# Conditioned transformer block on eight cores: root seeded by Ln and Exp, q and k turned inside q/k/v, maxima in their own banks, splits reordered

**Profile.** One profiled execution on the slowest core, in us unless ns is written; L12 is line 12 of the kernel. 1 busy time (PEld: TensorE's weight loads), 2 busy tenths in 40 slices (PEclk: granted clock), 3 DMA queues, 4 the chain that ended last, 5 costly groups with the idle time before them and its releaser, 6 DMA issues.

```text
span 139.3 us, 3115 instructions; the slowest of 8 cores (134.6 to 139.3 us)
## 1 busy us (share of the span) xinstructions
PE 118.7 (85%) x1004; PEld 95.1 (68%) x1004; DVE 82.5 (59%) x195; ACT 74.0 (53%) x125; POOL 49.7 (36%) x67
## 2 busy tenths in 40 slices
PE   3901999897799999997894999999699999999990
PEld 3801899676789866674341376737598999989980
DVE  2139369987889788968799554265632656140023
ACT  2100167038289984565894339776673358535530
POOL 4016039310417007999993000010025082354420
PEclk9995569999999999999997579999999999999999
DMA  1799999200595400000000000000000000020002
GB/s 19 177 192 267 243 204 180 67 5 0 169 362 200 158 16 2 0 2 0 7 0 0 2 5 2 0 0 5 2 2 0 5 0 0 5 85 0 0 0 85
DMA packets 5324, 8.59 MB, mean 62 GB/s; under 512 B 1167, under 2 KB 3515, under 8 KB 5310
## 3 DMA queue, kind: packets, MB, share of 16 engines
q1 hardware_dynamic: 4868, 8.38, 23.2%
q10 hardware_dynamic: 442, 0.03, 0.3%
HBM read 7.79 MB, written 0.59 MB: 60 GB/s over the span
## 4 chain that ended last, share of the span: by engine, by line
PE 69%; DVE 9%; DMA 8%; issue 6%; ACT 4%; DVEq 1%; SPq 1%; ACTq 0%
DMA wm<-in_L_cond_w_mod 8%; PE ps_a L409 6%; PE ps_c L284 4%; PE ps_a L284 4%; PE ps_a L463 3%; PE ps_d L463 3%; DVE max_parts L981 2%; PE ps_b L284 2%; PE ps_b L533 2%; DVE neg_max L966 2%; PE ps_d L533 2%; PE ps_d L540 2%; PE ps_b L534 2%; PE ps_b L540 2%; PE ps_d L511 2%
## 5 line engine op out<-in xcount | busy, mean ns | idle before, releaser
L966 DVE TENSOR_REDUCE neg_max<-ps_a 128x2 f32<-128x512 f32 x32 | 21.4, 687 | 6.2 <-PE ps_a L409 5.4
L1151 POOL TENSOR_TENSOR g_lo<-squares,g_hi 128x256 fp32r<-128x256 f32 x17 | 12.8, 755 | 21.5 <-ACT g_hi L750 21.1
L284 PE MATMUL ps_b<-ident 128*128 128x128 f32 x100 | 16.7, 332 | 2.4 <-POOL ident L1161 2.4
L284 PEld LDWEIGHTS ps_b<-ident 128*128 128x128 f32 x100 | 15.6, 243 | 3.7 <-issue 3.6
L1128 POOL TENSOR_TENSOR rstd<-var_eps,neg_half 128x2 f32<-128x2 f32 x4 | 2.8, 693 | 34.1 <-DVE var_eps L859 34.1
L409 PE MATMUL ps_a<-kT,qT 54*128 54x256 f16 x64 | 12.2, 293 | 2.4 <-DVE neg_max L966 2.2
L1154 POOL TENSOR_TENSOR w_lo<-w_raw,w_hi 128x864 fp32r<-128x864 f32 (+1 forms) x5 | 11.3, 2276 | 0.4 <-POOL wp_c L1205 0.2
L726 ACT ACTIVATE probs<-ps_c,score_scale 128x1024 f32<-128x1024 f32 x8 | 8.9, 1113 | 2.9 <-PE ps_c L449 2.9
L726 ACT ACTIVATE probs<-ps_b,score_scale 128x1024 f32<-128x1024 f32 x8 | 8.9, 1114 | 2.2 <-PE ps_b L449 2.1
L409 PEld LDWEIGHTS ps_a<-kT,qT 54*128 54x128 f16 x64 | 3.9, 97 | 8.6 <-issue 6.7
L284 PE MATMUL ps_c<-ident 128*128 128x128 f32 x48 | 8.5, 300 | 0.0
(11 more groups left out here) (242 smaller groups left out, 332.1 us busy)
## 6 DMA issues: line engine op xcount, KB each, us to landing
wm<-in_L_cond_w_mod SPq DMA_DIRECT2D x1, 1296.0 KB, 18.6
w_raw<-in_L_cond_w SPq DMA_DIRECT2D x1, 1296.0 KB, 10.4
w_raw<-in_L_cond_w SPq DMA_DIRECT2D x1, 1152.0 KB, 7.1
wq_raw<-in_L_cond_w_qkv SPq DMA_DIRECT2D x3, 288.0 KB, 11.0
wm<-in_L_cond_w_mod SPq DMA_DIRECT2D x1, 648.0 KB
res<-in_x SPq DMA_DIRECT2D x2, 288.0 KB, 10.2
gates<-gates_scratch SPq DMA_DIRECT2D x2, 288.0 KB, 3.4
out_x<-gated SPq DMA_DIRECT2D x4, 144.0 KB, 1.8
```

Source lines behind the costliest of these rows:

```text
L284: pe.matmul(dst[:, 0:P], ident[:, :], ident[:, :], start=True, stop=True)
L966: dve.tensor_reduce(neg_max[s][:, quad // 2, qt, parity, j:j + 2], ps_a[:, BANK * parity:BANK * (parity + 1)].rearrange("p (j n) -> p j n" ...
L1151: pool.tensor_tensor(g_lo[s][:, m, :], g_full[:, n % G_BUFS, :], g_hi[s][:, m, :].bitcast(F32), ALU.subtract).then_inc(g_lo_kept, 1)
```

**Timings so far.**

| | before |
|---|---|
| runs, us | 142.03, 147.97, 142.0 (median 142.03) |
| profiled execution, its own time, us | 140.89 |
| span of its slowest core, us | 139.3 |
| PE busy | 118.7 us, 85% |
| DVE busy | 82.5 us, 59% |
| ACT busy | 74.0 us, 53% |
| POOL busy | 49.7 us, 36% |
| chain of waits | PE 69%, DVE 9%, DMA 8%, issue 6%, ACT 4% |

**Reference program.**

```python
mod = swish(c) @ w_mod + b_mod
sh_msa, sc_msa, g_msa, sh_mlp, sc_mlp, g_mlp = split(mod, 6, axis=1)
xn = ln(x) * (1 + sc_msa) + sh_msa
q, k, v = heads(xn @ w_qkv + b_qkv)          # 16 heads of 18
q, k = ln(q, g_q), ln(k, g_k)                # per head, EPS = 1e-6
attn = softmax(einsum('bhqd,bhkd->bhqk', q, k) * 18 ** -0.5)
x = x + g_msa * (einsum('bhqk,bhkd->bhqd', attn, v) @ w_proj + b_proj)
xn2 = ln(x) * (1 + sc_mlp) + sh_mlp
x = x + g_mlp * (gelu(xn2 @ w1 + b1) @ w2 + b2)      # 1152 wide between
```

**Patch.**

- The reciprocal root of q's and k's variance is seeded on ScalarE, as Exp(-0.5 Ln(var)); one Newton iteration follows, 4 steps in place of 11.
- TensorE turns sequence 0's q and k, and computes the first four units of maxima, between the passes of sequence 1's q/k/v; some identity products go, some come.
- The maxima have the two banks of `ps_b` to themselves; scores, output and MLP tiles change places among `ps_a`, `ps_b` and `ps_d`.
- The high part of the maxima is written by a reduction over an axis of one element, where it was a copy.
- w2's high part moves on ScalarE from before the scores to the end of sequence 0's scores; its low part, and w1's, are taken on GpSimd in smaller pieces. w2's bias split moves to later on VectorE.

```diff
+++ after.py
@@ -30,8 +30,7 @@
 SLOT = 64
 MROW = 3 * HD
 EPS = 1e-6
-RSQRT_SEED = float(0x5F3759DF)
-NEWTON = 11
+NEWTON = 4
...
-        ps_scores = (ps_b, ps_c)
-        ps_o = (ps_d, ps_a)
+        ps_max = ps_b
+        ps_scores = (ps_a, ps_c)
+        ps_o = (ps_d, ps_b)
         ps_up = (ps_d, ps_c)
-        ps_down = (ps_b, ps_d)
+        ps_down = (ps_a, ps_d)
         MOD_T = BANK
 
...
                             pe.matmul(dst[half], t_hi[s][:, k, tok], wq_hi[:, k, half, :], start=(k == 0), stop=False)
+
+                def qkv_x_lo(s, t):
                     if t == 0:
...
                             pe.matmul(dst[half], t_lo[s][:, k, tok], wq_hi[:, k, half, :], start=False, stop=False)
 
...
+                    tok, dst = qkv_rows(s, t)
                     for half in (1, 0):
                         mm = pe.matmul(dst[half], t_c[s][0:CK, tok], wq_c[0:CK, half, :], start=False, stop=True)
...
                         if u == 0:
-                            pe.wait_ge(q_kept, 2 + s)
...
+                            if s == 0:
+                                pe.wait_ge(q_kept, 2)
+                            else:
                                 pe.wait_ge(q_kept_act, 1)
-                            pe.wait_ge(k_kept, 2 * (s + 1))
                         if s > 0 or u >= 2:
                             pe.wait_ge(max_done, UNITS * s + u - 1)
                         at = SLOT * parity
                         for jj in range(2):
                             j = 2 * quad + jj
-                            mm = pe.matmul(ps_a[:, BANK * parity + jj * TOK:BANK * parity + (jj + 1) * TOK],
+                            mm = pe.matmul(ps_max[:, BANK * parity + jj * TOK:BANK * parity + (jj + 1) * TOK],
                                            qT[s][at:at + MROW, j, qt * P:(qt + 1) * P], kT[s][at:at + MROW, j, :], start=True, stop=True)
                         mm.then_inc(max_scores, 1)
 
                 def turn_max(s, half):
                     pe.wait_ge(max_split, 2 * (2 * s + half + 1))
                     if s == 0 and half == 0:
-                        dst = ps_b
...
+                        dst = ps_a
+                        pe.wait_ge(v_kept, 3)
                     elif s == 0:
 
                         dst = ps_d[:, 3 * TOK:4 * TOK]
...
-                        dst = ps_a
+                        dst = ps_b
                     for t in range(TT):
...
-                        pe.wait_ge(q_kept, 3)
...
 
+                    if s == 0 and g == 0:
+
+                        pe.wait_ge(q_kept, 3)
+                        pe.wait_ge(k_kept, 3)
                     if s == 1 and g == 0:
                         pe.wait_ge(max_kept, 4)
...
-                                pe.wait_ge(w2_lo_done, 3)
+                                pe.wait_ge(w2_lo_done, MT)
...
-                qkv_lo(0, 0)
-                qkv_lo(0, 1)
+                qkv_x_lo(0, 0)
+                qkv_x_lo(0, 1)
+                qkv_w_lo(0, 0)
+                qkv_c(0, 0)
+                qkv_w_lo(0, 1)
+                qkv_c(0, 1)
+                modulate(1)
                 turn_x(1)
-                modulate(1)
                 gate_rows_of()
+                keep_warm(6, ps_d[:, MOD_T:])
                 qkv_hi(1, 0)
-                qkv_lo(1, 0)
                 turn_mod(1)
+                qkv_x_lo(1, 0)
+                qkv_w_lo(1, 0)
+                qkv_c(1, 0)
...
+                turn_qk(0, 0)
                 qkv_hi(1, 1)
-                qkv_lo(1, 1)
+                turn_qk(0, 1)
+                qkv_x_lo(1, 1)
+                maxima(0, 0, 2)
+                qkv_w_lo(1, 1)
+                maxima(0, 2, 3)
+                qkv_c(1, 1)
+                maxima(0, 3, 4)
                 pe.wait_ge(v_kept, 3)
-                keep_warm(6, ps_a)
-                turn_qk(0, 0)
                 keep_warm(2, ps_a)
-                turn_qk(0, 1)
-                keep_warm(8, ps_a)
-                pe.wait_ge(v_kept, 4)
-                for u in range(12):
+                for u in range(4, 8):
                     maxima(0, u, u + 1)
-                    keep_warm(2, ps_c)
+                    keep_warm(2, ps_a)
+                for u in range(8, 12):
+                    maxima(0, u, u + 1)
+                    keep_warm(2, ps_a)
                 turn_max(0, 0)
                 maxima(0, 12, 13)
                 turn_qk(1, 0)
                 maxima(0, 13, 14)
                 turn_qk(1, 1)
-                maxima(0, 14, 15)
-                pe.wait_ge(max_kept, 1)
-                keep_warm(2)
-                maxima(0, 15, 16)
-                keep_warm(3)
+                maxima(0, 14, 16)
+                keep_warm(2, ps_a[:, 2 * TOK:])
                 scores(0, 0)
+                maxima(1, 0, 2)
                 scores(0, 1)
-                maxima(1, 0, 2)
                 turn_max(0, 1)
                 pv(0, 0)
                 for g in range(2, GROUPS):
                     maxima(1, 2 * g - 2, 2 * g - 1)
                     scores(0, g)
                     maxima(1, 2 * g - 1, 2 * g)
+                    pv(0, g - 1)
                     if g == 6:
                         turn_max(1, 0)
-                    pv(0, g - 1)
                 maxima(1, 14, 16)
                 pv(0, GROUPS - 1)
-                keep_warm(3)
+                keep_warm(3, ps_a)
                 turn_o_back(0)
-                turn_max(1, 1)
                 scores(1, 0)
                 scores(1, 1)
-
-                pe.wait_ge(max_kept, 4)
-                keep_warm(4, ps_a[:, 2 * TOK:])
+                turn_max(1, 1)
+                keep_warm(3, ps_b[:, 2 * TOK:])
                 turn_o(0)
                 pv(1, 0)
                 scores(1, 2)
                 pv(1, 1)
                 scores(1, 3)
-                keep_warm(2, ps_a[:, 2 * TOK:])
                 project(0, 0)
                 scores(1, 4)
                 project(0, 1)
@@ -618,17 +635,15 @@
                 scores(1, 6)
                 pv(1, 4)
                 scores(1, 7)
+                pv(1, 5)
 
                 pe.wait_ge(gated1_ready, 2)
-                keep_warm(2, ps_d)
-                pv(1, 5)
                 keep_warm(3, ps_d)
                 pv(1, 6)
+                turn_x1(0)
                 pv(1, 7)
-                turn_x1(0)
-                keep_warm(2)
                 turn_o_back(1)
-                keep_warm(4)
+                keep_warm(3, ps_a)
                 mlp_up(0, 0)
...
+                def seed(s):
+
+                    act.wait_ge(newton[s], 1)
+                    act.activation(qk_tmp[s][:, :, :], qk_var[s][:, :, :], ACT.Ln).then_inc(seeded, 1)
+                    act.wait_ge(seeded, 2 * s + 1)
+                    act.activation(qk_r[s][:, :, :], qk_tmp[s][:, :, :], ACT.Exp, scale=-0.5).then_inc(seeded, 1)
...
-                    src = ((ps_b, ps_d[:, 3 * TOK:4 * TOK]), (ps_d, ps_a))[s][half]
+                    src = ((ps_a, ps_d[:, 3 * TOK:4 * TOK]), (ps_d, ps_b))[s][half]
...
+                def keep_w2_hi(n):
+                    third = slice(3 * n, 3 * (n + 1))
+                    if n == 0:
+                        act.wait_ge(w2_in, 16)
+                    act.activation(w2_hi[:, third, :], w2_raw[:, third, :], ACT.Copy).then_inc(w2_hi_done, 1)
...
                 square(0, 1)
+                keep_raw(0, 1)
+                seed(0)
                 modulated_short(0, 1, ps_c, x_turned, xc_hi_kept, xc_full_kept)
-                keep_raw(0, 1)
...
-                square(1, 0)
-                keep_raw(1, 0)
                 keep_qk_hi(0, 0)
                 keep_qk_hi(0, 1)
-                square(1, 1)
-                keep_raw(1, 1)
                 keep_k(0, 0)
+                square(1, 0)
                 keep_k(0, 1)
+                keep_raw(1, 0)
                 act.wait_ge(wp_in, 80)
                 act.activation(wp_hi[:, :, :], wp_raw[:, :, :], ACT.Copy).then_inc(wp_hi_done, 1)
                 act.activation(wp_c[:, :], wp_raw_c[:, :], ACT.Copy).then_inc(wp_hi_done, 1)
+                square(1, 1)
+                keep_raw(1, 1)
+                seed(1)
                 act.wait_ge(w1_in, 64)
                 for k in range(2):
                     act.activation(w1_hi[:, k, :], w1_raw[:, k, :], ACT.Copy).then_inc(w1_hi_done, 1)
-                act.wait_ge(w2_in, 16)
-                for n in range(3):
-                    third = slice(3 * n, 3 * (n + 1))
-                    act.activation(w2_hi[:, third, :], w2_raw[:, third, :], ACT.Copy).then_inc(w2_hi_done, 1)
+                act.activation(w1_c[:, :], w1_raw_c[:, :], ACT.Copy).then_inc(w1_hi_done, 1)
                 keep_qk_hi(1, 0)
                 keep_qk_hi(1, 1)
-                act.activation(w1_c[:, :], w1_raw_c[:, :], ACT.Copy).then_inc(w1_hi_done, 1)
...
                 keep_oT(0, 1)
+                keep_w2_hi(0)
+                keep_w2_hi(1)
                 keep_max(1, 1)
...
```

(103 more changed lines are left out.)

**Predicted.** The prediction saw sequence 1's q/k/v products bound the chain until about 41.9 us, then idle matmuls around the turning and VectorE's pace in the maxima. Sum: 142.0 - 3.3 - 2.5 + 0.3 = 136.5 us, range 132.0 to 140.5.

**After the run.** Change in run time: -6.3%.

| | before | changed |
|---|---|---|
| runs, us | 142.03, 147.97, 142.0, 142.05 (median 142.04) | 133.92, 133.14, 134.33, 132.03 (median 133.53) |
| profiled execution, its own time, us | 140.89 | 133.92 |
| span of its slowest core, us | 139.3 | 132.3 |
| PE busy | 118.7 us, 85% | 112.3 us, 85% |
| DVE busy | 82.5 us, 59% | 78.8 us, 60% |

The changed kernel is faster: ratio 0.9366, 95% interval 0.9259 to 0.9474. On a second chip four runs of it took 131.56 to 135.67 us (median 134.72), where the kernel before took 140.46 us in the median. Some executions of either kernel fall in a slower state; of these four only the fastest counts as free of it, so no interval is given for that chip.

The account below looks back on a forecast made before the run.

Parts of the forecast that it names:

- The start of the maxima, put at 3.3 us: Sequence 0's turning inside sequence 1's q/k/v products: first maximum at about 44 us instead of 47.36 us, a gain of 3.3 us.
- One or two table loads, sequence 1's products 2 us late: Ln and Exp on ScalarE: one or two table loads of 1.28 us expected, starting sequence 1's products some 2 us late.
- The case against the change: Four table loads, 5.1 us on sequence 1's path, and a lower TensorE clock over the scores: about 142 us; slower 0.07.
- The maxima at the same pace as before: After their earlier start, the maxima were to run at VectorE's pace, as before; no gain counted.
- 2.5 us for the cast of the maxima: VectorE's casts of 1.10 and 2.08 us, by reduction and later w2 split, to about 0.35 us each: 2.5 us gained.
- the cast of 0.33 us: The time of the maxima's cast on VectorE where GpSimd is quiet, against 1.10 and 2.08 us on the chain.
- 0.3 us of cost for the moved w2 split: w2 split moved after 75 us, with ScalarE and GpSimd mostly idle at 75 to 90 us: 0.3 us allowed as cost.
- The lower clock: In the case against the change: a denser TensorE is granted a lower clock over the scores, adding a little.

**Why the prediction was right, and where its steps missed.**

The measured 133.53 us lies within 132.0 to 140.5 us, 3 us below the 136.5 us named, and faster, as forecast. The terms that missed all erred to the slow side, so it was the width of the range and not the sum that took the time in. The main cause is that sequence 0's q and k are turned, and its maxima begun, inside sequence 1's q/k/v, for which the seed of the root by Ln and Exp makes them ready early enough. Counted from the same point near 24 us (VectorE's write of the low part of sequence 0's input), the first maxima start 4.3 us earlier (18.16 against 22.49 us), the first exponential comes 6.0 us earlier (33.81 against 39.83 us) and the last copy of Gelu's high part 6.2 us (102.85 against 109.04 us), all on the slowest core. With that order alone undone the last copy comes 4.7 us later and the kernel is at 0.9804 of before in place of 0.9366; with the seed alone undone it is at 1.0165, slower than before, and at 0.9725 when that kernel's waits are filled with products that compute nothing. The parts need each other, so their prices can't be added up.

- **The start of the maxima, put at 3.3 us.** The mechanism was right, the size was low: 4.3 us.
- **One or two table loads, sequence 1's products 2 us late.** This missed. There was no load: Ln and Exp follow each other at 32.14 and 32.49 us, 0.26 us each, and the products start at 34.90 us where they started at 35.62 us, which is the earlier landing of the weights: counted from the same point it is 10.82 us in both. The Trainium skill, ScalarE: Activation LUTs, section "Table sets: the hidden batching unit", names a set that holds both exp and ln; the trace agrees, with 2 table loads in the whole program before and after. The case against the change, built on four loads and a lower clock for a denser TensorE, did not come: no load, and less half clock than before.
- **The maxima at the same pace as before.** Not quite: from the first maxima to the first exponential it is 15.65 us, where it was 17.34 us. With w2's split put back it is 17.1 us on cores at full clock, so most of this is the moved split.
- **2.5 us for the cast of the maxima, by a reduction in its place and w2's split moved away.** VectorE's time came out, but not by the reduction alone. High and low part took 1.09 + 0.17 and 2.08 + 0.16 us before, and 0.17 + 0.50 and 0.16 + 0.17 us in the changed kernel: 2.5 us less. The reduction alone, in the kernel before, brought 0.4% within an interval that includes no difference: the cast's wait moved to the subtraction behind it (0.82 and 1.65 us). The Trainium skill, SBUF — State Buffer, section "Who interferes with whom", says that a VectorE instruction with two SBUF inputs contends with a GpSimd instruction that reads SBUF, and that a reduction on trn2 does not contend; these traces agree, with 0.15 to 0.17 us for the reduction in every place. The second subtraction is short in the changed kernel because GpSimd is idle there (65.59 to 72.16 us): with w2's split put back it took 1.56 us. What these 2.5 us of VectorE are worth in the whole time is not shown. And the cast of 0.33 us, read as one beside a quiet GpSimd, had GpSimd at work beside it (55.55 to 57.61 us); with GpSimd idle, at 80.92 us, it took 0.17 us.
- **0.3 us of cost for the moved w2 split, as ScalarE and GpSimd were mostly idle from 75 to 90 us.** Wrong in sign, and the reading holds for GpSimd alone: ScalarE was busy there for 8.24 of the 15 us in the kernel before. With the split before the scores again, the kernel took 136.57 us, 0.9758 of before: 2.54 us of ScalarE on the high part of w2, the MLP's second weights, hold up sequence 1's q and k. The first exponential comes 1.45 us later on the cores whose clock stayed full, and 4.2 us later on the slowest, where half clock followed.
- **The lower clock, in the prediction only as a threat to the changed kernel.** It was in the kernel before, on all eight cores: on the slowest, TensorE waited 1.99 us for VectorE, and the clock was 0.5 for over 5 us. With Newton's steps back TensorE waited 3.28 us and later 1.07 us, and two stretches at 0.5 followed. Products on the identity put into those waits took that kernel from 1.0165 to 0.9725 of before. In the changed kernel's MLP all eight cores wait 1.47 us; the clock fell on three of them, and their last copy comes 1.57 us later than on the five others (102.85 against 101.28 us). So a wait ahead of dense products can be paid twice, which the prediction's sum had no term for. Why the same wait is followed by half clock on one core and not on another stays open.

Part of the gain is given back. The first exponential of sequence 1 is 9.2 us earlier (49.46 against 58.67 us), the last copy 6.2 us. Between VectorE's modulation for sequence 0's MLP and the first MLP product lie 4.5 us where it was 3.1 us: the load of Gelu's table stands behind a copy of sequence 1's output, and with it starts 1.1 us after the modulation (87.93 us), where it started 0.2 us ahead of it (96.72 us). That chain is read from the traces; it wasn't tried on the chip. The other 1.6 us are the half clock in the MLP of the slowest core.

How much of the whole belongs to the clock can be estimated from the cores. Up to the first exponential of sequence 0 the clock is full on the slowest core of either kernel, so the 6.0 us gained by then are not the clock's. Behind it, the kernel before lost at least 1.9 us at the last copy on its slowest core (109.04 against 107.18 us on the core with the least half clock, which has some too, worth perhaps another 1.6 us), and the changed kernel lost 1.57 us. By this estimate some 2 of the 6.2 us are the clock's. A run that fills the waits of the kernel before, which would settle it, wasn't made.

**What to carry to other kernels.**

Price a wait of TensorE by the granted clock behind it too: look at the rows of the clock for the stretch after each idle place, in the kernel before as well, and on every core, since the same wait may be followed by half clock on some cores only. When an operation waits for another engine, ask which operation behind it would wait in its stead; moving the other engine's work helps, replacing the one operation may not. An order that packs dependent work between products pays only if what it depends on is early enough: with the slow root it cost more than the loose order until its waits were filled.

**What the runs showed of the hardware.**

- TensorE's granted clock fell from full to 0.5 behind waits of TensorE on the slowest core of five of the kernels here: 1.99 us of waiting before the change, 1.47 us in the changed kernel's MLP, 3.28 us with Newton's steps back, 1.38 us with w2's split back, 1.30 us with the reduction alone. Matmuls there took up to 1.8 times as long (1.93 against 1.07 us for 16 turnings).
- The same wait was not followed by half clock on every core of the same execution: 1.47 us on three of eight, 1.38 us on four of eight, waits of some 3.3 us and of 1.3 us on all eight. One such stretch in the MLP cost 1.57 us at the last copy of Gelu's high part.
- Fourteen products that compute nothing (nine of them in a row took 2.27 us) made a kernel 4.4 points faster.
- A two-input subtraction of 128 x 16 numbers took 0.17 us, and 1.65 us while GpSimd split weights; a reduction of as many took 0.15 to 0.17 us beside the same work.
